# GpSimd normalises the right half of each input tile, and late transposes move in between fc1 products

### What is the reference?

```python
x = L0_attn_inputs                                   # (2, 4096, 4096), float32
x = x + _layernorm(attn(_layernorm(x)))              # no gamma, beta in these norms
x = x + _layernorm(ffn(_layernorm(x)))

def attn(x):
    x = conv1d(x, conv_w, 3 taps, 'SAME') + conv_b   # 4096 -> 3072 channels
    q, k, v = split(x); ...                          # causal attention in blocks of 128
    return o @ proj_w + proj_b                       # 1024 -> 4096

def ffn(h):
    w = sum(top_k(h @ gate_w, 2))
    shared = relu(h @ up_w) ** 2 @ down_w
    routed = ((h @ fc1_w) @ expert_w * w) @ fc2_w
    return layernorm(shared + routed, gamma, beta)
```

### Which lines change?

VectorE normalises columns 0 to 2047 of every input tile, and GpSimd columns 2048 to 4095 (`normalise_right`), counted by a new semaphore `anp`. GpSimd does the halves of tiles 0 to 6 before its first weight load, and those of tiles 7 and 8 before its fourth. TensorE waits for the right half ahead of a tile's third group of transposes. Late in the projection, the transposes of tiles 6 and 7 are put between halves (`kh`) of the first two fc1 products, and the gates of tiles 4 to 7 behind them.

```diff
@@ sp_program
             if s >= 4:
                 sy.wait_ge(sem["an"], s - 3)
+                sy.wait_ge(sem["anp"], s - 3)
@@ pool_program
+        def normalise_right(t):
+            rows = tile_rows(t)
+            po.wait_ge(sem["ar"], t + 1)
+            if t >= 2:
+                po.wait_ge(sem["atr"], 4 * (t - 1))
+            po.tensor_scalar(t1s[t % 2][0:rows, 2048:D], xin[XBUF[t]][0:rows, 2048:D], s_mv[t % 2][0:rows, 0:1],
+                             s_r[t % 2][0:rows], ALU.subtract, ALU.mult).then_inc(sem["anp"], 1)
+
+        for t in range(NTILE - 2):
+            normalise_right(t)
         for n in range(3 * NPH):
             p, i = n // 3, n % 3
             if n == 0:
                 po.wait_ge(sem["ax3"], 32)
             if n == 3:
+                normalise_right(NTILE - 2)
+                normalise_right(NTILE - 1)
                 po.wait_ge(sem["ax0"], 48)
             if n == 4:
                 po.wait_ge(sem["an"], NTILE - 1)
+                po.wait_ge(sem["anp"], NTILE - 1)
@@ pe_fc1_head
-    def pe_fc1_head(te, p):
+    def pe_fc1_head(te, p, kh):
         m, h = FC1_HEAD[p]
-        for kh in range(2):
-            loaded(te, 2 * m + kh)
-            ...
-        it.then_inc(sem["m1"], 1)
+        loaded(te, 2 * m + kh)
+        for j in range(16):
+            ...
+        if kh == 1:
+            it.then_inc(sem["m1"], 1)
@@ pe_program
         for t in range(NTILE):
-            te.wait_ge(sem["an"], t + 1)
             ...
             for g in range(4):
+                if g == 0:
+                    te.wait_ge(sem["an"], t + 1)
+                if g == 2:
+                    te.wait_ge(sem["anp"], t + 1)
             ...
-        for g in range(4):
-            pe_t2_group(te, 6, g)
+        pe_t2_group(te, 6, 0)
+        pe_t2_group(te, 6, 1)
         te.wait_ge(sem["pev"], 40)
         te.wait_ge(sem["pea"], 24)
-        pe_fc1_head(te, 0)
-        pe_fc1_head(te, 1)
-        for g in range(4):
-            pe_t2_group(te, 7, g)
+        pe_fc1_head(te, 0, 0)
+        pe_t2_group(te, 6, 2)
+        pe_t2_group(te, 6, 3)
+        pe_fc1_head(te, 0, 1)
+        pe_fc1_head(te, 1, 0)
+        pe_t2_group(te, 7, 0)
+        pe_t2_group(te, 7, 1)
+        pe_fc1_head(te, 1, 1)
+        pe_t2_group(te, 7, 2)
+        pe_t2_group(te, 7, 3)
+        for t in range(4, 8):
+            pe_gate(te, t)
         te.wait_ge(sem["tgv"], 16)
         te.wait_ge(sem["tga"], 16)
-        for t in range(4, 8):
-            pe_gate(te, t)
-        pe_fc1_head(te, 2)
-        pe_fc1_head(te, 3)
+        for p in range(2, 4):
+            for kh in range(2):
+                pe_fc1_head(te, p, kh)
@@ act_program, rstd; dve_program, input_stats
             if t >= 2:
                 ....wait_ge(sem["an"], t - 1)
+                ....wait_ge(sem["anp"], t - 1)
@@ dve_program, normalise
-            ve.tensor_scalar(t1s[t % 2][0:rows], xin[XBUF[t]][0:rows], s_mv[t % 2][0:rows, 0:1],
+            ve.tensor_scalar(t1s[t % 2][0:rows, 0:2048], xin[XBUF[t]][0:rows, 0:2048], s_mv[t % 2][0:rows, 0:1],
                              s_r[t % 2][0:rows], ALU.subtract, ALU.mult).then_inc(sem["an"], 1)
@@ dve_program, ahead of the first cbias
+        ve.wait_ge(sem["anp"], NTILE)
```

More of the change, by code:

```diff
@@ L809, in pe_gate @@
         it.then_inc(sem["ggm"], 1)
-    def pe_fc1_head(te, p):
+    def pe_fc1_head(te, p, kh):
         m, h = FC1_HEAD[p]
-        for kh in range(2):
-            loaded(te, 2 * m + kh)
[L815 to L818, removed]
-        it.then_inc(sem["m1"], 1)
+        loaded(te, 2 * m + kh)
+        for j in range(16):
+            k = kh * 16 + j
+            it = te.matmul(pbf[4 + p % 4], wslot[slot_of(2 * m + kh)][:, j * 128 : (j + 1) * 128],
+                           t2T[h][:, k * 512 : (k + 1) * 512], start=(k == 0), stop=(k == DC - 1))
+        if kh == 1:
+            it.then_inc(sem["m1"], 1)
     def pair_bank(j, i):
@@ L1122, in rstd @@
                 se.wait_ge(sem["an"], t - 1)
+                se.wait_ge(sem["anp"], t - 1)
             se.activation(r, s_mv[t % 2][0:rows, 1:2], AF.Ln, bias=eps_col[0:rows], scale=1.0).then_inc(
@@ L1420, in input_stats @@
                 ve.wait_ge(sem["an"], t - 1)
+                ve.wait_ge(sem["anp"], t - 1)
             for i in range(8):
```

### What did one profiled run look like?

How to read it: one execution, slowest core, us unless ns; L and a number is a source line. 1 busy time by engine, 2 the same in 40 slices (tenths; PEclk the granted TensorE clock), 3 DMA queues, 4 the chain that set the end, 5 groups by cost and what they waited for, 6 DMA issues and landing times.

```text
span 3103.8 us, 56106 instructions; the slowest of 8 cores (3078.3 to 3103.8 us)
## 1 busy us (share of the span) xinstructions
PE 2963.5 (95%) x21094; PEld 2007.9 (65%) x21094; DVE 2020.7 (65%) x3196; ACT 1074.7 (35%) x1763; POOL 411.1 (13%) x780
## 2 busy tenths in 40 slices
PE   4999999998899999999999999999999999999995
PEld 3888888744344444444444444478888888888883
DVE  8788888734466531344444444477777799798886
ACT  5777777654461100122222222212121213222222
POOL 0111111200001111111111111111111111111110
PEclk8999999999998999999999999999999999999997
DMA  8999999999886789788988999889999887999886
GB/s 253 141 158 156 161 153 159 148 125 159 220 247 123 125 130 153 130 144 145 142 140 138 150 153 156 140 267 209 221 232 217 206 290 194 226 247 253 228 265 236
DMA packets 160645, 569.54 MB, mean 183 GB/s; under 512 B 19153, under 2 KB 45297, under 8 KB 152562
## 3 DMA queue, kind: packets, MB, share of 16 engines
q0 software_dynamic: 101760, 414.34, 73.7%
q1 hardware_dynamic: 50986, 139.64, 14.1%
q10 hardware_dynamic: 7632, 11.97, 2.0%
HBM read 773.58 MB, written 132.14 MB: 292 GB/s over the span
## 4 chain that ended last, share of the span: by engine, by line
PE 82%; DMA 9%; DVE 5%; issue 2%; ACT 1%; DVEq 0%; SPq 0%; ACTq 0%; POOL 0%; POOLq 0%
PE ps L828 29%; PE ps L1068 27%; PE ps L930 13%; PE ps L995 3%; PE ps L1039 2%; DMA pool<-downbf 2%; DMA pool<-projw 1%; DMA pool<-wconv 1%; PE ps L760 1%; DMA moesp<-pool 1%; PE ps L817 1%; PE ps L748 1%; DMA pool<-xpad 1%; DMA pool<-wq 1%; DVE pool L1424 1%
## 5 line engine op out<-in xcount | busy, mean ns | idle before, releaser
L1068 PE MATMUL ps<-pool 128*128 128x256 bf16 x8960 | 981.7, 273 | 18.8 <-DVE pool L1788 18.7
L1068 PEld LDWEIGHTS ps<-pool 128*128 128x128 bf16 x8960 | 875.0, 98 | 125.5 <-issue 24.0
L828 PE MATMUL ps<-pool 128*128 128x512 bf16 x4368 | 944.0, 379 | 1.5 <-DVE pool L1659 0.8
L828 PEld LDWEIGHTS ps<-pool 128*128 128x128 bf16 x4368 | 427.0, 98 | 517.5 <-issue 4.1
L930 PE MATMUL ps<-pool 128*128 128x256 bf16 x4608 | 504.1, 273 | 5.8 <-DVE pool L1483 3.9
L930 PEld LDWEIGHTS ps<-pool 128*128 128x128 bf16 x4608 | 450.4, 98 | 59.5 <-issue 7.4
L1782 DVE TENSOR_TENSOR pool<-pool 128x1024 bf16<-128x1024 bf16 x320 | 220.4, 689 | 180.0 <-PE ps L1068 129.4
L1281 ACT ACTIVATE pool<-ps 128x512 f32<-128x512 f32 x156 | 93.0, 597 | 529.4 <-PE ps L828 380.3
L710 POOL DMA_DIRECT2D pool<-downbf x260 | 137.2, 528 | 687.8 <-PE ps L1068 630.2
L1788 DVE TENSOR_TENSOR pool<-pool 128x1024 bf16<-128x1024 bf16 x320 | 218.6, 683 | 0.4
L1286 ACT ACTIVATE ps<-ps 128x512 f32<-128x512 f32 x128 | 74.5, 582 | 304.7 <-DVE ps L1704 123.3
(11 more groups left out here) (238 smaller groups left out, 2918.0 us busy)
## 6 DMA issues: line engine op xcount, KB each, us to landing
pool<-downbf POOLq DMA_DIRECT2D x260, 512.0 KB, 7.8
pool<-wconv POOLq DMA_DIRECT2D x144, 512.0 KB, 11.7
pool<-upw POOLq DMA_DIRECT2D x128, 512.0 KB, 10.5
downbf<-downw POOLq DMA_DIRECT2D x118, 512.0 KB, 12.5
pool<-xpad SPq DMA_DIRECT2D x15, 2048.0 KB, 10.4
pool<-downw POOLq DMA_DIRECT2D x60, 512.0 KB, 8.9
pool<-fc1w POOLq DMA_DIRECT2D x32, 512.0 KB, 9.7
x2sp<-pool SPq DMA_DIRECT2D x8, 2048.0 KB, 9.2
```

Source lines behind the costliest of these rows:

```text
L828: it = te.matmul(pbf[pair_bank(j, i)], w[:, k * 128 : (k + 1) * 128], x[:, k * 512 : (k + 1) * 512], start=(k == 0), stop=(k == 15))
L1068: it = te.matmul(pbf[down_bank(f, i)][:, p * 256 : (p + 1) * 256], dfm7[:, 2 * gr + a, fi, p * 128 : (p + 1) * 128], b[:, a, bi], start=(g ...
```

### What were the times without the change?

| what | value |
|---|---|
| time, median of 3 runs (lowest to highest) | 3188.46 us (3109.63 to 3472.59) |
| the profiled execution | 3104.86 us |
| its span, slowest core | 3103.8 us |
| TensorE busy | 2963.5 us (95%) |
| VectorE busy | 2020.7 us (65%) |
| ScalarE busy | 1074.7 us (35%) |
| GpSimd busy | 411.1 us (13%) |
| last normalising of a tile begins | 82.46 us |
| first matmul of the convolution | 92.56 us |

### What was expected?

It took VectorE to set the prologue's tile period, ScalarE and input close behind, and TensorE to be 95% busy behind the late stretch. Gains of 6 - 1.5 + 4, about 8 us, gave 3099 us; range 3085 to 3190 us.

### Faster or slower?

Slower: a run takes 0.93% more time than it did.

The changed kernel took 3140.29 us (median of 5 runs, 3134.18 to 3318.75) against 3115.22 us before (median of 5, 3109.63 to 3472.59); the ratio is 1.0093, with a 95% interval of 1.0073 to 1.0113. The medians differ by 25 us; by the ratio the change costs about 29 us.

What follows compares the result with a forecast made beforehand.

Steps and rivals of the forecast that it cites:

- GpSimd's half is 2.4 to 4.8 us and mostly hidden: Prologue: GpSimd's half at VectorE's statistics pace is 2.4 us, at most twice that, mostly hidden since TensorE needs it late.
- a slow GpSimd half as the way to a slower kernel: Prologue: a GpSimd half of 8 us or more becomes the tile's period, weights late too: 3120 us; chance of slower 0.04.
- The gain expected of the prologue: Prologue: halving VectorE's normalising saves 0.8 us a tile over eight tiles, 6 us.
- The 6.9 us a tile: Prologue: expected tile period, from 7.69 us, with VectorE at some 6.5, ScalarE about 6.3 and input about 6.2 us.
- The late weights: Convolution weight loads queue behind GpSimd's last two halves and come later; 1 to 2 us taken off the gain.
- The late stretch: Late projection: products cover TensorE's waits before transposes and gates, 2.23 and 1.26 us plus smaller ones, some 4 us gained.

### Why was the prediction wrong?

The forecast was about 3099 us, 8 us faster; the kernel became slower, 3140.29 us at a ratio of 1.0093 (1.0073 to 1.0113). That 3140 lies inside the forecast's range, 3085 to 3190 us, is luck: the range was made wide for the scatter of the times before, not for this loss. The main cause: GpSimd's normalising of half a tile takes 7.24 us, and while it runs a normalising instruction of VectorE does not get on, so VectorE's half, 1.28 us by itself, shows 6.84 us and ends 1.08 us behind GpSimd's. The tile's period rose from 7.69 to 12.24 us, and the convolution started 32.5 us later. With GpSimd's instruction cut to 64 columns, the other 1984 left out and the waits and the order kept, VectorE's half took 1.28 us, the period was 6.68 us and the convolution started at 83.7 us, 41 us before the changed kernel.

**The step that failed: GpSimd's half is 2.4 to 4.8 us and mostly hidden.** Both parts of it missed, and the sum put nothing down for GpSimd's half. The size was taken from VectorE's pace in the statistics; GpSimd takes 3.4 ns a column: (7.24 - 0.58) us over the 1984 columns between its half and the 64-column run. That is its own pace: one half beside a VectorE that stood idle for most of it took 7.27 us. And the prediction looked for hiding only on the side of TensorE, which wants the right half late. It was VectorE that could not run beside it. That this is a holding of one instruction by the other, and not a wait on a semaphore, is borne out three times: giving the statistics four buffers, so that they no longer wait for GpSimd, left the period at 12.24 us; an instruction of VectorE on convolution weights, the like of which takes 0.69 us, took 7.57 us inside GpSimd's last half; and VectorE's half ended 1.08 us behind GpSimd's end whether it had been held for 5.76 us, in the changed kernel, or for 1.48 us, with GpSimd put behind VectorE's half. Not every instruction of VectorE is held: with that order the eight statistics of a tile lay nearly all inside GpSimd's instruction and took 4.83 us. What sets the two kinds apart no run shows; VectorE's half in steps of two elements was meant to, but was hardly slower (1.44 us for 1.34) and was held as before.

The Trainium skill, "SBUF — State Buffer", section "SBUF: two separate sides", says that VectorE and GpSimd share one pair of SBUF ports that is locked for a whole instruction, that VectorE asks for it in its two-port fast modes, and that whichever starts first keeps the other out entirely. This case's trace agrees: VectorE's half behind GpSimd's shows 6.84 us for 1.28, GpSimd's 64 columns behind VectorE's half show 2.62 us for 0.58, and the statistics keep their 4.83 us beside GpSimd. The Trainium skill, "GPSIMD Engine Reference", section "Engine selection", calls GpSimd about half as fast as VectorE on two inputs and near line rate on one; this one-input instruction took 7.24 us against 1.28, 5.7 times as long, and the measurement decides.

**The period is a sum, not a maximum.** The prediction named a slow GpSimd half as the way to a slower kernel, and priced it as the tile's period itself: 8 us, 3120 us. The half took less than that, 7.24 us, and the loss was larger, since the steps follow one another. From the end of VectorE's half to the next GpSimd half 3.95 us pass (83.64 to 87.59: TensorE's first group, ScalarE's copies, and only then, in ScalarE's order, the factor of the next tile), then 7.24 us, then 1.08 us until VectorE's half is done: 12.27 us. Turning the order round, GpSimd behind VectorE's half with four buffers, took the 3.95 us out of the loop: 8.56 us a tile and the convolution at 103.0 us, with GpSimd no faster. That is still later than the 92.3 us without any split.

**The gain expected of the prologue.** The 6.9 us a tile that the prediction put down for VectorE, ScalarE and the input were near: 6.68 us in the run with 64 columns on GpSimd, the input then moving at 286 GB/s. The gain was there for the case that GpSimd's part cost nothing, 8.6 us instead of 6.

**The late weights.** The convolution took 3.5 us more (511.6 for 508.1 us), where 1.5 us were set aside. TensorE's idle time in it rose from 2.7 to 5.1 us (mean of eight cores), so most of the 3.5 us is waiting. Five weight loads were issued together at 120.91 us, behind GpSimd's last half and 4.9 us before the first matmul, where the kernel before had issued four at 79.10, 13.5 us ahead; the chain of waits goes through a weight load of 16.29 us there. That the late loads are the cause was not tested.

**The late stretch.** Four us were expected and 7.3 us came: 51.1 to 43.8 us from the first gate to the paired products. The order alone, on the old prologue, gave 42.5 to 44.4 us. Over the eight cores TensorE's idle time in it fell from 7.4 to 2.3 us (means). The four us had been counted on the one profiled core, which stood 4.8 us before the change; on five others TensorE stood a further 2.7 to 3.6 us between gates, for no wait that the profile shows. TensorE's busy time fell as well, from 43.2 to 41.2 us for the same products, at a mean granted clock of 0.88 to 0.92 for 0.80 to 0.86, which the prediction had not counted.

The sum as measured: 32.5 + 3.5 - 7.3, and 0.5 us less in the attention and projection, makes 28.2 us at the first paired product, close to the 29 us of the result.

### What carries over to other kernels?

Before work is moved from VectorE to GpSimd, look at what VectorE will do in that time: an instruction there that runs at about twice the pace of the statistics (here 0.63 ns a column for 1.18) may be held for GpSimd's whole instruction, and then halving it can make it longer. Where both must work at the same time, start GpSimd's long instruction right behind VectorE's short one and beside work that is not held (here the statistics): with four buffers for mean and factor, that took the tile from 12.24 to 8.56 us. It did not win back the 7.69 us of the kernel without the split. Price GpSimd by a run of the very instruction, not by VectorE's pace, and follow the tile's loop through every engine, since a period is the sum of what follows in turn.

### What did the runs show of the hardware that was not expected?

- GpSimd's normalising of 128 x 2048 float32 to bfloat16 took 7.24 us, that of 128 x 64 took 0.58 us.
- A held VectorE instruction ended 1.08 us behind GpSimd's end, in the changed kernel (83.64 against 82.56) and with the order turned round (46.35 against 45.27) alike; a held instruction on convolution weights ended 0.54 us behind (121.49 against 120.95).
- The holding goes both ways: GpSimd's instruction, begun 0.05 us behind VectorE's, took 8.84 us for 7.24, and with 64 columns, begun 0.06 us behind, 2.62 us for 0.58: the 1.60 and 2.04 us more are longer than VectorE's half alone (1.34 and 1.35 us), so it waited into the next VectorE instruction as well.
- Reading and writing in steps of two elements cost VectorE's half little, 1.44 us for 1.34, and did not free it: 6.91 us inside GpSimd's instruction.
